# Fill of a five-convolution pipeline ordered by half jobs on every engine, with one layer read out in two parts

### Which function is being tuned?

```python
# x: (32, 16, 256, 256) float32; five 3x3 convolutions, 16 channels to 16, padding 1
y0 = conv(posit8(x), posit8(W0)) + b0          # posit(8, 1) rounding of input and weights
y1 = conv(relu(conv(y0, w1) + b1), w2) + b2 + y0     # layers 1 and 2 of the kernel
y2 = conv(relu(conv(y1, v1) + c1), v2) + c2 + y1     # layers 3 and 4 of the kernel
rel = tril(i - j)
nd = log(|c*rel| + 1) / (log(|c*max(rowmax(rel), |L*init|)| + 1) + 1e-6)
out = y2 + (relu(nd[..., None] * W1 + mb1) @ W2 + mb2)    # added per pixel and channel
```

### Which lines change?

Four things change. The order of TensorE's chunks in steps 1 and 2 puts layer 0 ahead of layer 2, as the later steps already do. ScalarE's fill alternates single half jobs of x with the readings-out, where it took two half jobs at a time. VectorE's fill places residual(0) and residual(1) between the two half jobs of a chunk instead of behind both, and moves the small normalisation operations; GpSimd copies the halo of layer 2 ahead of the mask of (1, 2). Layer 3 is read out in two activations, one for each band, each with its own signal, and a chunk of TensorE waits for its banks band by band where the chunk two turns back signals so.

```diff
 def order_of(s):
     order = [(1, s), (3, s - 2), (0, s + 1), (2, s - 1), (4, s - 3)]
-    if s < 3:
-        order = [(1, s), (3, s - 2), (2, s - 1), (0, s + 1), (4, s - 3)]
...
-SIGNALS = [1, 1, 1, 1, SLOTS]
+SIGNALS = [1, 1, 1, BANDS, SLOTS]
...
+            def wait_for_banks(l, i, band):
+                if TURN[l, i] >= 2:
+                    m, j = ORDER[TURN[l, i] - 2]
+                    if SIGNALS[m] > 1:
+                        pe.wait_ge(read_out[m], SIGNALS[m] * j + SIGNALS[m] // BANDS * (band + 1))
+                    elif band == 0:
+                        pe.wait_ge(read_out[m], j + 1)
...  # large, small and bias, when they open the bank:
+                            if begin and dx == 0 and band == 1:
+                                wait_for_banks(l, i, 1)
...  # ScalarE, evacuate_shifted
-                for off, at, m in pieces(BANK * i - PITCH, n, FLAT_S):
-                    a = act.activation(t[l][:, :, PITCH + at:PITCH + at + m], banks(l, i)[:, :, off:off + m],
-                                       ACT.Relu, bias=b[:, l:l + 1])
-                a.then_inc(read_out[l], 1)
+                for k in range(SIGNALS[l]):
+                    slots = slice(SLOTS // SIGNALS[l] * k, SLOTS // SIGNALS[l] * (k + 1))
+                    for off, at, m in pieces(BANK * i - PITCH, n, FLAT_S):
+                        a = act.activation(t[l][:, slots, PITCH + at:PITCH + at + m], banks(l, i)[:, slots, off:off + m],
+                                           ACT.Relu, bias=b[:, l:l + 1])
+                    a.then_inc(read_out[l], 1)
...  # ScalarE, the fill (the Abs and Ln of the normalisation stay among these)
-            take_x(3)
+            take_half(6)
             evacuate_shifted(1, 0)
+            take_half(7)
             evacuate_aligned(1)
-            take_x(4)
-            for s in range(1, LAST):
+            take_half(8)
+            evacuate_shifted(1, 1)
+            take_half(9)
+            evacuate_aligned(2)
+            take_half(10)
+            evacuate_shifted(1, 2)
+            take_half(11)
+            evacuate_shifted(3, 0)
+            evacuate_aligned(3)
+            hidden(0)
+            take_half(12)
+            evacuate_shifted(1, 3)
+            take_half(13)
+            evacuate_shifted(3, 1)
+            evacuate_aligned(4)
+            take_x(7)
+            hidden(1)
+            for s in range(4, LAST):
...  # VectorE, the fill
             posit_of(2)
+            posit_of(3)
             dve.wait_ge(ln_step, 2)
...
-            posit_of(3)
+            posit_half(8)
+            residual(0)
+            posit_half(9)
...
+            posit_half(10)
+            residual(1)
+            posit_half(11)
-            for s in range(1, LAST):
+            for s in range(3, LAST):
                 posit_of(s + 3)
                 residual(s - 1)
                 result(s - 3)
...  # GpSimd
             for s in range(LAST):
-                mask(1, s)
                 if s == 2:
                     halo(2)
+                mask(1, s)
```

More of the change, by code:

```diff
@@ L262, in bias @@
                     for band in range(BANDS):
+                        if begin and h == 0 and band == 1:
+                            wait_for_banks(4, c, 1)
                         for p in range(2):
@@ L342, in to_aligned @@
                 products(l, c, src, window)
[L344 to L348, removed]
             def conv(l, i):
-                wait_for_banks(l, i)
+                wait_for_banks(l, i, 0)
                 if l == 0:
@@ L389, in magnitude_and_sign, with take_half @@
                 act.activation(sgn[:, u % 2, 0:n], src, ACT.Sign).then_inc(sgn_ready, 1)
-            def take_x(v):
[L392 to L398, removed]
+            def take_half(k):
+                if k >= len(PARTS):
+                    return
+                v, h = PARTS[k]
+                n = 2 * PITCH * (JOBS[v][1] - JOBS[v][0])
+                act.wait_ge(x_landed[k % XBUFS], 16 * (k // XBUFS + 1))
+                magnitude_and_sign(k + 1, x_in[:, k % XBUFS, 0:n], n)
+            def take_x(v):
+                take_half(2 * v)
+                take_half(2 * v + 1)
             def evacuate_aligned(c):
@@ L441, in _ @@
             magnitude_and_sign(0, raw[:], WCOLS)
-            act.wait_ge(consts_landed, 64)
             take_x(0)
@@ L445, in _ @@
             take_x(2)
+            act.wait_ge(consts_landed, 64)
             evacuate_aligned(0)
-            take_x(3)
+            take_half(6)
             evacuate_shifted(1, 0)
+            take_half(7)
+            evacuate_aligned(1)
             act.activation(absc[:, 0:1], scl[:, 0:1], ACT.Abs).then_inc(ln_step, 1)
             act.activation(absc[:, 1:2], scl[:, 1:2], ACT.Abs, scale=scl[:, 2:3]).then_inc(ln_step, 1)
-            evacuate_aligned(1)
+            take_half(8)
+            evacuate_shifted(1, 1)
+            take_half(9)
+            evacuate_aligned(2)
             act.wait_ge(ln_step, 1)
@@ L503, in posit, with posit_half @@
                 last.then_inc(q_ready, 1)
-            def posit_of(v):
-                if v >= len(JOBS):
+            def posit_half(k):
+                if k >= len(PARTS):
                     return
+                v, h = PARTS[k]
                 r0, r1 = JOBS[v]
@@ L512, in posit_of @@
                     dve.wait_ge(conv_done[0], v - 2)
[L513 to L516, removed]
+                slots = slice(2 * h, 2 * h + 2)
+                posit(k + 1, 2 * PITCH * (r1 - r0), q[:, slots, at * PITCH:(at + r1 - r0) * PITCH],
+                      q[:, slots, 0:2 * PITCH] if r1 % RING_Q == 1 else None)
+            def posit_of(v):
+                posit_half(2 * v)
+                posit_half(2 * v + 1)
             def residual(c):
@@ L575, in mask @@
                     return
-                pool.wait_ge(read_out[l], i + 1)
+                pool.wait_ge(read_out[l], SIGNALS[l] * (i + 1))
                 f0, f1 = BANK * i, BANK * i + width_of(l, i)
```

### What does the profiler show before the change?

One profiled execution on the slowest core, in us unless ns is written; L12 is line 12 of the kernel. 1 busy time (PEld: TensorE's weight loads), 2 busy tenths in 40 slices (PEclk: granted clock), 3 DMA queues, 4 the chain that ended last, 5 costly groups with the idle time before them and its releaser, 6 DMA issues.

```text
span 544.6 us, 17539 instructions; the slowest of 8 cores (541.9 to 544.6 us)
## 1 busy us (share of the span) xinstructions
PE 448.2 (82%) x8128; PEld 182.0 (33%) x8128; DVE 359.0 (66%) x496; ACT 236.0 (43%) x270; POOL 129.6 (24%) x153
## 2 busy tenths in 40 slices
PE   0026615558999999999999999899999999999995
PEld 0001101113343344333433334333433344344452
DVE  4999799934949595969696868787887522222403
ACT  3232724106755536363737282818172515143420
POOL 0001301131216411451244123610271211011000
PEclk9997857768999999999999999999999999999998
DMA  6521120200015070606060506060602020203115
GB/s 160 169 87 54 40 78 20 60 1 2 3 27 133 3 156 2 156 4 156 2 158 3 157 2 157 2 156 2 138 4 78 2 79 2 79 3 79 48 34 156
DMA packets 15625, 36.17 MB, mean 66 GB/s; under 512 B 2240, under 2 KB 3008, under 8 KB 15552
## 3 DMA queue, kind: packets, MB, share of 16 engines
q1 hardware_dynamic: 15552, 35.05, 24.8%
HBM read 18.26 MB, written 16.78 MB: 64 GB/s over the span
## 4 chain that ended last, share of the span: by engine, by line
PE 62%; DVE 16%; POOL 12%; ACT 6%; issue 2%; DMA 1%; SPq 0%; DVEq 0%; ACTq 0%
PE psum L288 34%; PE psum L304 21%; POOL t L586 8%; PE psum L271 7%; ACT t L418 5%; POOL t L595 4%; DVE rnd L493 2%; DVE mag L491 2%; DVE big L489 2%; DVE half L485 1%; DVE exps L478 1%; DMA b<-in_b 1%; DVE mag L474 1%; DVE t L524 1%; DVE o L536 1%
## 5 line engine op out<-in xcount | busy, mean ns | idle before, releaser
L288 PE MATMUL psum<-t,w 64*64 64x512 f32 (+1 forms) x2112 | 239.8, 600 | 28.3 <-POOL t L586 12.7
L304 PE MATMUL psum<-t,w 32*32 32x512 f32 (+2 forms) x4224 | 162.5, 601 | 22.1 <-POOL t L604 14.1
L418 ACT ACTIVATE t<-psum,b 128x2048 f32<-128x2048 f32 (+17 forms) x50 | 67.3, 1378 | 202.0 <-PE psum L288 103.2
L586 POOL TENSOR_SCALAR t<-t,cst 128x4 f32<-128x4 f32 (+2 forms) x100 | 75.6, 790 | 312.1 <-ACT t L418 312.1
L288 PEld LDWEIGHTS psum<-t,w 64*64 64x64 f32 x2112 | 80.5, 136 | 185.5 <-issue 166.1
L304 PEld LDWEIGHTS psum<-t,w 32*32 32x32 f32 x4224 | 74.4, 104 | 92.4 <-issue 66.4
L536 DVE SCALAR_TENSOR_TENSOR o<-psum,b_out,t 128x512 f32<-128x512 f32 x64 | 43.6, 744 | 90.8 <-PE psum L288 47.2
L524 DVE SCALAR_TENSOR_TENSOR t<-psum,b,t 128x512 f32<-128x512 f32 x64 | 43.6, 742 | 68.3 <-PE psum L304 58.5
L435 ACT ACTIVATE hid<-logs,ml,norm 128x256 f32<-128x256 f32 x128 | 70.6, 661 | 7.3 <-PE psum L288 7.3
L386 ACT ACTIVATE mag<-x_in 128x1032 f32<-128x1032 f32 (+1 forms) x34 | 34.8, 1025 | 56.6 <-DVE rnd L493 51.1
L288 PE MATMUL psum<-q,wq 64*64 64x512 bf16 x256 | 17.8, 396 | 37.9 <-DVE q L499 37.9
(11 more groups left out here) (33 smaller groups left out, 131.1 us busy)
## 6 DMA issues: line engine op xcount, KB each, us to landing
out<-o SPq DMA_DIRECT2D x64, 256.0 KB, 6.0
x_in<-in_x SPq DMA_DIRECT2D x28, 516.0 KB, 6.4
x_in<-in_x SPq DMA_DIRECT2D x6, 387.0 KB, 6.3
w<-in_w SPq DMA_DIRECT2D x4, 192.0 KB, 5.0
raw<-in_w SPq DMA_DIRECT2D x1, 192.0 KB, 2.6
cst<-in_const SPq DMA_DIRECT2D x1, 66.5 KB, 5.2
wm<-in_mlp SPq DMA_DIRECT2D x1, 32.0 KB, 5.6
scl<-in_scalars SPq DMA_DIRECT2D x1, 1.5 KB, 5.6
```

Of the source, the lines that this page charges most:

```text
L288: mm = pe.matmul(put[HALF * z:HALF * (z + 1), 2 * band + p, lo:lo + n], big_w[lanes, band, dx], cols(src, lanes, 2 * band + z), start=begi ...
L304: mm = pe.matmul(put[at:at + QUAD, 2 * band + p, lo:lo + n], small_w[lanes, band, dx], cols(src, lanes, 2 * band + z), start=begin and dx ...
L418: a = act.activation(t[l][:, :, PITCH + at:PITCH + at + m], banks(l, i)[:, :, off:off + m], ACT.Relu, bias=b[:, l:l + 1])
L586: a = pool.tensor_scalar(edge, edge, cst[:, keep:keep + 1], None, ALU.mult)
```

### What were the times without the change?

| | before |
|---|---|
| median of 3 runs | 547.14 us |
| profiled execution | 546.44 us |
| span of its slowest core | 544.6 us |
| TensorE matmul busy | 448.2 us (82%) |
| VectorE busy | 359.0 us (66%) |
| ScalarE busy | 236.0 us (43%) |
| GpSimd busy | 129.6 us (24%) |

### What was predicted before the run?

Behind the fill TensorE bounds the kernel; between 42 and 126 us nothing does alone, engines waiting for each other in program order. 547.1 - 24 (fill) - 2 (split read-out) = 521 us, range 514 to 529.

### What happened to the run time?

The edit saved 5.4% of the run time.

The changed kernel takes 517.26 us (median of 4 runs, 516.94 to 517.49) where the kernel before takes 546.82 us in the same comparison; the ratio is 0.9459, with a 95% interval of 0.9443 to 0.9476. The profiled execution took 517.38 us, its slowest core 515.5 us. The times of the experiments are medians of the runs in which no group of cores ran at a lower clock than the rest, which leaves out one run of 589.5 us and one of 525.83 us.

What follows compares the result with a forecast made beforehand.

Steps and rivals of the forecast that it cites:

- The step of 24 us in the fill: In the fill, the new order removes waits in program order, so step 4 starts about 24 us earlier.
- the duration given to a convolution: In the fill, each TensorE convolution was taken to last 6 to 8 us when following the new order.
- a risk to the worse side: TensorE's clock may stay low longer when the convolutions come earlier; no size given.
- The step of 2 us for the split read-out: Layer 3's split read-out removes most 0.6 us waits, 3.8 us in all, for added activation overhead; counted as 2 us.
- The way to slower: Residuals between half jobs hold VectorE, half jobs 11 to 13 come late, layer 0 starves the pipeline; ends at 550 us.

### Why the prediction of 521 us held, and where its parts were off

**The direction, the place and most of the size were right.** It said that the engines waited for each other in program order during the fill, that an earlier start of the full pipeline moves the end, and that about 24 us would go there and 2 us in the steps behind; the kernel took 517.26 us, inside 514 to 529 and 3.7 us below the forecast. The number is closer than its parts, by luck: the fill gave 6.4 us more than was counted, the 2 us behind it did not come, and the two misses partly cancel.

**The main cause.** VectorE has 121 us of work ahead of step 4 in either kernel. Before, it waited 31.4 us in between, mostly for convolutions whose banks it was to read out; now it never waits between 8 us and the start of step 4 (the first step behind the fill), and step 4 starts 30.4 us earlier (129.8 against 160.2 us). The test that takes work from VectorE alone shows that this engine sets the fill of the changed kernel: with one of the ten operations left out of every half job, VectorE had 6.1 us less work ahead of step 4, TensorE had as much as with all ten, and step 4 started 6.1 us earlier, though the first matmul moved by only 1.4 us. Four undoings, one at a time, give the link between VectorE's waits and the time:

| kernel | VectorE's waits in the fill | time | over the changed one |
|---|---|---|---|
| changed | 0 | 517.26 | |
| constants waited for first again | 2.4 | 519.47 | 2.2 |
| residuals behind both half jobs again | 4.2 | 520.57 | 3.3 |
| half jobs in pairs ahead of the read-outs again | 10.4 | 525.70 | 8.4 |
| layer 2 ahead of layer 0, mask ahead of halo again | 17.6 | 533.21 | 16.0 |
| before | 31.4 | 546.82 | 29.6 |

Every gap on VectorE comes out at the end, less 0.2 to 2.0 us. The 2.28 us that TensorE waits for VectorE ahead of step 4 in the changed kernel fit this: with the constants waited for first that wait is still there (2.29 us) and the loss is nearly the whole gap, while in the other three undoings, and before, TensorE runs into step 4 without it. So in those kernels it is TensorE's chain that comes last, after it had waited for a residual, a read-out or a halo copy that came late, and VectorE's gap shows how far the chain had fallen behind. The four undoings add up to 29.9 us, against 29.6 us in all; that they meet so closely is not shown to be more than chance, since they act on each other, and moving the normalisation operations (3.7 us of VectorE's waits before) was not undone by itself.

**The step of 24 us in the fill was undersized, by 6.4 us.** Residual(c) is VectorE's addition that reads out chunk c of layer 2. The prediction put residual(0) at 81 us and residual(1) at 106; they came at 78.5 and 99.75. One source is missed outright: ScalarE no longer waits for the constants ahead of the first half jobs of x, and TensorE's first matmul comes at 34.27 instead of 36.66 us. The prediction did not have this term. With the wait put back the kernel took 519.47 us, residual(0) came at 80.64 us, as predicted, and residual(1) at 101.89, still 4.1 us ahead of the prediction. These 4.1 us are the other source, the duration given to a convolution, 6 to 8 us. Between the halo copy, put at 85 us, and the end of (2, 1), put at 106, stand (3, 0), (0, 3) and (2, 1), which comes to about 7 us for each. In the changed kernel they began at about 84.0 and ended at about 98.8 us: (3, 0) and (2, 1) took about 5.7 and 6.9 us, but (0, 3), a chunk of layer 0 with bf16 products and fewer of them, only 1.6:

```profile
89.66 1.05 PE L299 MATMUL psum<-q,wq 64*64 64x512 bf16 x16
90.64 0.65 PE L317 MATMUL psum<-q,wq 32*32 32x512 bf16 x32
91.94 3.37 PE L317 MATMUL psum<-t,w 32*32 32x512 f32 x64 [0.65 <-ACT t L430]
95.25 7.10 PE L299 MATMUL psum<-t,w 64*64 64x512 f32 x64
```

So (2, 1) was finished before VectorE came to residual(1) at 99.75 us, and it was VectorE's own work, and no convolution, that set this time. The clock helped. Once the gaps were closed the granted clock reached 0.88 from 70 to 84 us and 1.00 behind that, with both levels of the clock, 1.2 and 2.4 GHz, mixed in the first; a chunk behind a long wait in the kernel before took about 8.1 us (5.79 and 2.35 us, from 96.91 us on), (3, 0) now about 5.7. The Trainium skill says in "TensorE: Matmul & The Clock Gate", section "What's actually happening", that the slow clock is the default and activity lifts it; the two traces agree, with 0.52 before, at 4.73 us busy of 14, and 0.88 now, at 14.00 of 14. The prediction named the clock as a risk to the worse side; it fell to the better.

**The step of 2 us for the split read-out failed.** It took the waits of 0.6 us for the read-out of layer 3 as saved. With the read-out put back whole, and nothing else, the kernel took 516.82 us, so the split is worth nothing. Only 16 of the 64 opening products start early; the others still stand 0.78 us for the second half of the read-out and then take 2.15 us, hardly less than the 2.28 us of all 64 together. That the bands run side by side explains it, and fits the program, but was not isolated.

**What bounds the new fill was half seen.** The prediction said that residual(2), behind two half jobs, would end about together with (4, 0), so that little more could be won by order: TensorE waits 2.28 us there. It did not say that VectorE's work sets the whole fill, and put the uncertainty on TensorE's clock instead. TensorE's busy time ahead of step 4 fell by 4.2 us, against 30.4 us for the start of that step.

**The way to slower did not appear.** The prediction's way to a slower kernel was that residuals between the half jobs hold VectorE back and starve layer 0. VectorE waited for neither, and TensorE waited 5.5 us for the posits of (0, 2) and 0.27 us for those of (0, 4).

**What stays open.** From step 4 on the traced core of the changed kernel is about 1.3 us slower than the one before (385.7 against 384.4 us). Part of that is this core: in the seven others of the same execution the stretch takes 383.6 to 384.8 us. One gap of 0.8 us in layer 0's products, which nothing in the profile releases, is in both kernels with the new fill, whole and split; the rest was not traced. Which of TensorE's order and GpSimd's order carries more of their common 16 us was not separated.

### What carries over to other kernels?

In the fill of a pipeline, add up the work of each engine ahead of the first full step and compare it with the time of that step: the engine that is fullest sets a floor, and its waits are losses; here each of them came out at the end, less 0.2 to 2.0 us. Order the other engines' programs so that what this engine will need next is done before it asks; here that meant read-outs between single half jobs, and the halo ahead of the mask. Check first whether that engine's own work, and not only its order, is what the other engines wait for: here taking 6.1 us of work off it moved step 4 by 6.1 us. Look, too, at how much of the consumer's program a bank freed in two parts really lets start: here it was 16 of 64 products, and it was worth nothing.

### What did the runs show of the hardware that was not expected?

Leaving one operation out of VectorE's half jobs also shortened the steps in which VectorE is not the bound: after step 4 the traced core took 383.2 us where it took 385.7. From 135 to 500 us the mean of GpSimd's copies of ring rows fell from 910 to 743 ns with the same 26 copies:

```profile
L635 POOL COPY t<-t 128x516 f32<-128x516 f32 x26 | 22.9, 910 | 0.8
```

```profile
L633 POOL COPY t<-t 128x516 f32<-128x516 f32 x26 | 18.6, 743 | 0.8
```

The first is the changed kernel, the second the one with the operation left out (groups by line; busy us, mean ns, idle before). That the two engines hinder each other would fit, but no run isolates it. Nor do the shorter copies explain the 2.5 us: behind step 4 TensorE waited 5.5 us for them in the changed kernel and 5.7 us with the operation left out. What went is a wait of 2.1 us for ScalarE's read-outs. Where the 2.5 us come from stays open.
